# A transformer layer on eight cores: second layernorm's output on VectorE, half of the transposes evicted by ACT, the end's steps reordered

### What is the reference?

```python
# x: (8, 2048, 1024) float32, 16 heads of 64
def attn(x):                              # wq, wk, wv: 1024 x 1024, with biases
    xq, xk, xv = x @ wq.T + bq, x @ wk.T + bk, x @ wv.T + bv
    xq, xk = rope(xq), rope(xk)           # pairs of neighbouring columns rotated
    scores = einsum("bhqd,bhkd->bhqk", q, k) / sqrt(64)
    return einsum("bhqk,bhkd->bhqd", softmax(scores), v)

def ffn(x):                               # one projection 1024 -> 1024
    return fp16(fp8_e4m3(x)) @ fp16(fp8_e4m3(weight)).T + bias

x = layernorm(x + attn(x))
x = layernorm(x + ffn(x))
```

### Which lines change?

The second layernorm's output was one ACT activation with a scale and a bias, the bias `nmr` made by a small VectorE operation; it is now one VectorE `tensor_scalar` (subtract, multiply). The second half of each tile's transposes, evicted by VectorE before except for tiles 14 and 15, is evicted by ACT for all tiles. The steps of the second layernorm's inverse deviation and output move one step ahead for tiles 0 to 11, and in the end the first F job of tile 13 moves from step 512 to 514, and the steps of tiles 12 to 15 change as shown.

```diff
@@ -122,7 +122,7 @@
     for k, t in enumerate(tiles):
         at(BN1, bn[k], t)
         at(YQ, yq[k], t)
-        at(Y1, yq[k] + 1, t)
+        at(Y1, yq[k] + (1 if t < 14 else 2), t)
 
 
 def transpose(t, n):
@@ -174,13 +174,13 @@
 tile(10, 492, 1, 3)
 tile(11, 500, 1, 2)
 tile(12, 506, 1, 2)
-place(("F", 13, 0), 512, 513)
+place(("F", 13, 0), 514, 515)
 place(("F", 13, 1), 515, 516)
 for _t in range(12):
     _n = JEND[JIDX["F", _t, 1]]
-    second(_t, _n + 1, _n + 5, _n + 7)
-second(12, 512, 514, 515)
-second(13, 517, 518, 519)
+    second(_t, _n + 1, _n + 4, _n + 6)
+second(12, 512, 513, 517)
+second(13, 518, 518, 519)
 TAIL = 14
 layernorm1((14, 15), (514, 514), 515, (516, 516))
 for _t in (14, 15):
@@ -188,7 +188,7 @@
 for _k, _t in enumerate((14, 15)):
     for _c2 in range(2):
         place(("F", _t, _c2), 519 + _k, 520 + _k)
-    second(_t, 519 + _k, 520 + _k, 521 + _k)
+    second(_t, 519 + _k, 519 + _k, 520 + _k)
 NEND = 527
 EVAC = {}
 for _j in range(len(JOBS)):
@@ -198,7 +198,7 @@
 
 def on_act(j):
     kind = JOBS[j][0]
-    return (j < FIRST and kind in "KQ" and j != 1) or (kind == "T" and JOBS[j][1] >= TAIL and JOBS[j][2] == 1)
+    return (j < FIRST and kind in "KQ" and j != 1) or (kind == "T" and JOBS[j][2] == 1)
 
 
 def in_scores(j):
@@ -283,7 +283,6 @@
     mv = sb("mv", (128, 8, 2))
     lnv = sb("lnv", (128, 8))
     rstd = sb("rstd", (128, 8))
-    nmr = sb("nmr", (128, 8))
     xr = sb("xr", (128, NT, D))
     xT_at = top[0]
     xT = sb("xT", (128, 4, NC, 512), BF16)
@@ -342,7 +341,7 @@
         sc_done, exp_done, pv_done, nrm = map(sem, ("sc_done", "exp_done", "pv_done", "nrm"))
         wq_dve = sem("wq_dve")
         bn1, rs1, y_ok, yq_ok = map(sem, ("bn1", "rs1", "y_ok", "yq_ok"))
-        bn2, rs2, nm_ok, o_act = map(sem, ("bn2", "rs2", "nm_ok", "o_act"))
+        bn2, rs2, o_ok = map(sem, ("bn2", "rs2", "o_ok"))
         st_out = [sem("st_out%d" % c) for c in range(4)]
         block = ctx.enter_context(nc.Block())
 
@@ -394,7 +393,7 @@
             for q in range(2, NQ):
                 load_wf(q)
             for i in range(NT):
-                e.wait_ge(o_act, i + 1)
+                e.wait_ge(o_ok, i + 1)
                 e.dma_start(out=out_h[i * 128:(i + 1) * 128, :], in_=zf[:, i % 4, :]).then_inc(st_out[i % 4], 16)
             for c in range(4):
                 e.wait_ge(st_out[c], 64)
@@ -570,7 +569,10 @@
                         e.wait_ge(job_mm, j + 1)
                         if JOBS[j][0] == "T":
                             _, t, half = JOBS[j]
-                            e.wait_ge(job_mm, JIDX["F", t - 2, 1] + 1)
+                            if t >= 2:
+                                e.wait_ge(job_mm, JIDX["F", t - 2, 1] + 1)
+                            elif t == 0:
+                                e.wait_ge(wq_dve, 6 * NQ)
                             e.activation(yqT.ap()[:, t % 2, 4 * half:4 * half + 4, :],
                                          bank_of(j).rearrange("p (c t) -> p c t", t=128),
                                          AF.Copy, bias=0.0, scale=1.0).then_inc(act_out, 1)
@@ -589,11 +591,6 @@
                     rstd_of(bn1, 3 * (ts[-1] + 1), ts[0] % 4, len(ts), rs1, 2 * gi)
                 for t in RS2.get(n, ()):
                     rstd_of(bn2, 3 * (t + 1), 4 + t % 4, 1, rs2, 2 * t)
-                for i in OUT.get(n, ()):
-                    s = 4 + i % 4
-                    e.wait_ge(nm_ok, i + 1)
-                    e.activation(zf[:, i % 4, :], zf[:, i % 4, :], AF.Identity,
-                                 bias=nmr[:, s:s + 1], scale=rstd[:, s:s + 1]).then_inc(o_act, 1)
 
         @block.vector
         def _(e):
@@ -791,13 +788,13 @@
                 for i in BN2.get(n, ()):
                     evicted(e, JIDX["F", i, 1])
                     if i >= 4:
-                        e.wait_ge(o_act, i - 3)
+                        e.wait_ge(o_ok, i - 3)
                     bn_tile(zf[:, i % 4, :], 4 + i % 4, bn2, 3 * i)
                 for i in OUT.get(n, ()):
                     s = 4 + i % 4
                     e.wait_ge(rs2, 2 * (i + 1))
-                    e.scalar_tensor_tensor(nmr[:, s:s + 1], mv[:, s, 0:1], -1.0, rstd[:, s:s + 1],
-                                           ALU.mult, ALU.mult).then_inc(nm_ok, 1)
+                    e.tensor_scalar(zf[:, i % 4, :], zf[:, i % 4, :], mv[:, s, 0:1], rstd[:, s:s + 1],
+                                    ALU.subtract, ALU.mult).then_inc(o_ok, 1)
 
     return nc
 
```

### Where does the old version spend its time?

One profiled execution on the slowest core, in us unless ns is written; L12 is line 12 of the kernel. 1 busy time (PEld: TensorE's weight loads), 2 busy tenths in 40 slices (PEclk: granted clock), 3 DMA queues, 4 the chain that ended last, 5 costly groups with the idle time before them and its releaser, 6 DMA issues.

```text
span 680.7 us, 18881 instructions; the slowest of 8 cores (674.8 to 680.7 us)
## 1 busy us (share of the span) xinstructions
PE 605.6 (89%) x6688; PEld 342.7 (50%) x6688; DVE 378.2 (56%) x828; ACT 535.5 (79%) x591; POOL 15.9 (2%) x34
## 2 busy tenths in 40 slices
PE   1799999999999999999999998898798887988844
PEld 0356555665555566655675544454354444544421
DVE  0355477656888882245635466543673439466373
ACT  0154999999999999998777997888698887888622
POOL 4000000000000000000000000000000000000000
PEclk9799999999999999999999997999798988999968
DMA  7999901213231110013000000000000000001012
GB/s 122 173 229 325 207 2 18 63 33 64 44 69 32 34 17 3 2 32 49 2 1 2 1 2 1 5 30 33 32 1 33 32 33 32 2 32 64 34 62 93
DMA packets 10312, 34.80 MB, mean 51 GB/s; under 512 B 1520, under 2 KB 1648, under 8 KB 9328
## 3 DMA queue, kind: packets, MB, share of 16 engines
q0 software_dynamic: 4176, 18.88, 13.8%
q1 hardware_dynamic: 6048, 14.72, 6.4%
HBM read 35.69 MB, written 8.39 MB: 65 GB/s over the span
## 4 chain that ended last, share of the span: by engine, by line
PE 70%; DVE 11%; issue 8%; ACT 7%; DMA 2%; DVEq 1%; ACTq 0%; POOL 0%; POOLq 0%
PE ps_sc L507 18%; PE ps_j L457 16%; PE ps_pv L536 15%; PE ps_j L467 10%; PE ps_j L490 8%; ACT PT L566 7%; DMA xT<-xTc 2%; PE ps_sc L519 2%; DVE bn L718 2%; DVE bn L719 2%; PE ps_j L488 2%; PE ps_j L477 1%; DVE on_s L681 1%; DVE yqT L635 1%; DVE raw L615 1%
## 5 line engine op out<-in xcount | busy, mean ns | idle before, releaser
L566 ACT ACTIVATE PT<-ps_sc 128x1024 bf16<-128x1024 f32 x512 | 501.0, 1023 | 73.8 <-PE ps_sc L507 54.8
L536 PEld LDWEIGHTS ps_pv<-va,PT 128*128 128x128 bf16 x4096 | 189.7, 98 | 73.5 <-issue 9.4
L536 PE MATMUL ps_pv<-va,PT 128*128 128x65 bf16 x4096 | 206.9, 195 | 2.0 <-DVE on_s L681 1.0
L507 PE MATMUL ps_sc<-qT,kT 64*128 64x512 bf16 x896 | 176.6, 390 | 25.0 <-ACT PT L566 18.9
L457 PE MATMUL ps_j<-xT,wk 128*128 128x512 bf16 x256 | 76.9, 391 | 14.5 <-DMA xT<-xTc 14.0
L457 PE MATMUL ps_j<-xT,wq 128*128 128x512 bf16 x256 | 83.5, 397 | 0.1
L467 PE MATMUL ps_j<-wv,xT 128*128 128x256 bf16 x512 | 77.5, 282 | 0.0
L490 PE MATMUL ps_j<-wfq,yqT 128*128 128x512 bf16 x256 | 74.9, 398 | 0.0
L507 PEld LDWEIGHTS ps_sc<-qT,kT 64*128 64x128 bf16 x896 | 44.2, 93 | 58.3 <-issue 36.6
L642 DVE TENSOR_TENSOR zf<-ps_j,xr 128x512 f32<-128x512 f32 x32 | 22.1, 691 | 75.1 <-PE ps_j L490 74.9
L627 DVE TENSOR_TENSOR va<-ps_j,bv_s 128x512 bf16<-128x512 f32 x32 | 22.2, 692 | 64.7 <-PE ps_j L467 46.3
(11 more groups left out here) (65 smaller groups left out, 323.1 us busy)
## 6 DMA issues: line engine op xcount, KB each, us to landing
xr<-x POOLq DMA_DIRECT2D x4, 2048.0 KB, 57.5
out<-zf SPq DMA_DIRECT2D x16, 512.0 KB, 2.6
wst<-wfh SPq DMA_DIRECT2D x16, 256.0 KB, 2.7
xT<-xTc POOLq DMA_DIRECT2D x3, 1024.0 KB, 31.9
wk<-wkg POOLq DMA_DIRECT2D x8, 256.0 KB, 5.6
wq<-wqg POOLq DMA_DIRECT2D x8, 256.0 KB, 11.0
wv<-wvg POOLq DMA_DIRECT2D x4, 512.0 KB, 11.0
xT<-xTc POOLq DMA_DIRECT2D x2, 512.0 KB, 11.5
```

Source lines behind the costliest of these rows:

```text
L507: i = e.matmul(ps_sc[:, n % 2, half * 512:(half + 1) * 512], kT[r0:r0 + 64, g % 2, hp, kt * 128:(kt + 1) * 128], qT[r0:r0 + 64, q_block(2 ...
L536: i = e.matmul(ps_pv[:, half, t * 65:t * 65 + 65], PT[:, n % 4, half * 512 + t * 128:half * 512 + (t + 1) * 128], va[:, g % 2, kt, h * 65: ...
L566: e.activation(PT[:, n % 4, :], ps_sc[:, n % 2, :], AF.Exp, bias=SHIFT, scale=0.125).then_inc(exp_done, 1)
```

### How fast was the old version?

| what | value |
|---|---|
| median of 3 runs | 681.24 us (680.59 to 681.42) |
| profiled execution, its own time | 682.28 us |
| its span, slowest core (core 5) | 680.7 us |
| spans of the 8 cores | 674.8 to 680.7 us |
| mean granted TensorE clock of core 5 | 0.965 |
| busy: PE, VectorE (DVE), ACT | 605.6, 378.2, 535.5 us |

### Faster or slower?

New time over old: 0.9661, so faster.

| | before | after |
|---|---|---|
| median | 681.09 us (680.59 to 681.42) | 658.29 us (656.31 to 658.86) |
| ratio | 1 | 0.9661, 95% interval 0.9639 to 0.9683 |
| spans of the 8 cores | 674.8 to 680.7 us | 652.1 to 654.5 us |
| profiled execution, its own time | 682.28 us | 656.31 us |
| mean granted TensorE clock, cores | 0.965 to 0.971 | 0.978 to 0.983 |

What follows compares the result with a forecast made beforehand. From about 440 us on TensorE sets the pace, with scores, PV and feed-forward jobs. The sum was 681.2 - 16 (stalls) + 2 (clock, short waits) - 4.5 (end) = 663 us, 657 to 671 in 8 of 10 cases.

Steps and rivals of the forecast that it cites:

- TensorE stands still for 16.0 + 7.1 us behind ACT: At the first twelve output steps TensorE idles behind ACT's nmr wait and 1.24 us output; about 16 us come back.
- Take off 2 us for a lower granted clock and new short waits: Loss of 2 us against the gain: lower granted clock, and short waits for statistics asked for a step earlier.
- VectorE about even, the evictions ready in time: VectorE swaps an eviction and nmr for a 0.81 us pass; ACT's 0.60 us evictions are ready before the preceding exponential ends.
- The end, 4.5 us forecast: Gain of some 4.5 us together from the last PV normalisation, the transposes' evictions and the closing outputs.
- An earlier PV normalisation: In the end, the last PV normalisation no longer stands behind a projection VectorE waited 1.50 us for; about 1 us gain.
- Transposes evicted ahead of the normalised rows: In the end, VectorE's transpose evictions precede normalised rows and statistics, taking nearly all of the projection's 2.67 us wait.
- Two shorter outputs at the close: At the close, two outputs of 0.81 us in place of 1.24 us give about 1 us more.
- The rival by which VectorE itself would hold TensorE for as long: VectorE's 0.81 us passes hold TensorE, evictions lengthen ACT, the end's gain is lost: 683 us; slower given 0.03.

### Why was the prediction right?

The forecast was 663 us (657 to 671) with faster as near certain; 658.29 us was measured, a gain of 22.8 us where 18 were forecast. The direction and the cause were right, and one term had the wrong sign.

**The main cause.** Ahead of most of the second-layernorm outputs ACT stopped for a 0.15 us VectorE product that stood late in VectorE's list, the exponentials queued behind it on ACT, and TensorE ran out of free score banks. With the output on VectorE as the only change, the kernel before took 661.8 us instead of 681.4, which is 19.6 of the 22.8 us. With the output left on ACT, passes of 1.24 us and all, but asked for three steps later, it took 661.4 us. So it was mainly the wait that cost the time, and not the engine that makes the output. With the output put back on ACT in the changed kernel the time was 684.2 us, although all the rest of the change stayed.

The pass itself is not free where ACT has no slack. Behind a wait it lengthens the stall: ACT waited 2.68 us and worked 1.24, and TensorE waited 3.88. Without a wait ahead of it, three passes in the kernel with the output back on ACT cost TensorE 0.5 to 0.9 us each.

The Trainium skill's page "Perfetto Trace Analysis" (Optimization Strategy) says to take the engine that one optimises for, find its gaps, and ask which semaphore it waits for there and which instruction updates it. Here that leads from TensorE's 23.4 us to ACT and, one step further, to VectorE's nmr, 17.7 us on that core.

**"TensorE stands still for 16.0 + 7.1 us behind ACT", of which about 16 come back: about right, a little too much.** On core 5, TensorE's idle time in the stage fell by 13.7 us. Its waits for ACT fell from 23.4 to 3.4 us and its waits for VectorE rose from 5.9 to 11.8, 14.1 us net. That the longest stalls would in part turn into waits for VectorE was foreseen, and they did.

**"Take off 2 us for a lower granted clock and new short waits": the step that failed.** The clock did not fall with a busier TensorE, it rose: 0.95 to 0.98 in the stage on core 5, and nearly the same matmuls were busy 5.1 us less (6.0 us by the median of the cores with complete records). The term should have been some 5 to 6 us of gain, not 2 us of loss. Of the new short waits there was one of 1.6 us on VectorE. The two errors partly cancel: 16 - 2 = 14 us were forecast for the stage, and 18.7 were measured.

The trace of the kernel before had it. Ahead of the stall at 574.70 us eight PV matmuls took 0.42 us, behind it 0.62 us. The granted clock was 1.00 from 560 to 574 us and 0.77 from 575 to 582, and within that 0.50 from 576 to 578, which is 1.2 GHz instead of 2.4. This stall was paid for twice, first as idle time and then at the lower level. These are the rows, core 5 before:

```profile
560.00:574.00 14.00, 10.82 (x145) 6.07 (x143) 12.51 (x26) 10.40 (x15) 0.00 (x0) 1.00 0.01 3
575.00:582.00 7.00, 7.00 (x75) 3.81 (x73) 4.37 (x11) 5.99 (x7) 0.00 (x0) 0.77 0.12 47
576.00:578.00 2.00, 2.00 (x25) 1.28 (x22) 1.80 (x4) 1.65 (x3) 0.00 (x0) 0.50 0.00 0
```

The Trainium skill's page "TensorE: Matmul & The Clock Gate" (What's actually happening) says that the throttled level is the default and that activity releases it. These rows agree with it, and by it a stage with less idle time should get more clock and not less. The runs go that way too: with the output on VectorE alone, or three steps later on ACT, the cores' mean clocks were 0.972 to 0.984, and with the output back on ACT they were 0.957 to 0.965, at or below the 0.965 to 0.971 of the kernel before.

**"VectorE about even, the evictions ready in time": right, and worth nothing.** ACT never sat idle before an eviction of an attention-stage transpose. With them back on VectorE the changed kernel took 657.1 us, ratio to before 0.9646 (0.9630 to 0.9663) against 0.9661 (0.9639 to 0.9683): they neither made nor cost a time that can be told.

**The end, 4.5 us forecast: right, 5.4 us measured.** With the old order of the end the changed kernel took 662.8 us, 4.6 us more. The forecast had three parts, and each can be read from a stretch behind the last exponential (medians of the cores):

| stretch | before | output on VectorE alone | changed kernel, old order | changed kernel |
|---|---|---|---|---|
| last exponential to the transposes of tiles 14 and 15 | 11.7 us | 12.9 us | 12.3 us | 10.6 us |
| from there to the first feed-forward product of tile 14 | 4.5 us | 4.5 us | 4.5 us | 2.3 us |
| from there to the end of the span | 18.9 us | 18.0 us | 18.0 us | 16.6 us |

An earlier PV normalisation was to give about 1 us: the first stretch is 1.1 us shorter. Transposes evicted ahead of the normalised rows were to take nearly all of a 2.67 us wait: the second is 2.2 us shorter. Two shorter outputs at the close were to give about 1 us: with the output on VectorE alone the third stretch is 0.9 us shorter. That run gains nothing in the end as a whole, because the passes of tiles 11 and 12, 0.80 us each, then stand ahead of the fp8 copies in VectorE's list in place of two nmr of 0.15 us, and the first stretch is 1.2 us longer. The new order takes that back and shortens the third stretch by another 1.4 us, which the forecast did not have; no run shows which of its steps does that.

The rival by which VectorE itself would hold TensorE for as long (683 us) was wrong by its size: its share was 11.8 us, 5.9 more than before.

### What carries over to other kernels?

When an engine with a fixed order of work waits for a tiny operation of another, look at where that operation stands in the other's list, not at its length: three steps of slack were worth as much here as taking the whole pass off the engine. In a forecast, a long stall of TensorE counts as its idle time and again for the lower clock that follows it; here that added 5 to 6 us to 13.7 us of idle time. Moving the evictions between two engines, neither of which TensorE waited for at that point, was worth nothing by itself; what paid was the removal of the meeting point between them.

### What did the runs show of the hardware?

Less idle time of TensorE went with a higher granted clock: 0.965 to 0.971 on the eight cores before, 0.978 to 0.983 after, and back to 0.957 to 0.965 with the output on ACT again. But idle time alone does not set it. With ACT's output three steps later, all cores had the same waits for ACT, and those with complete records 17.5 to 17.8 us of idle time in the stage. Four of the eight (1, 3, 5 and 6) were granted 1.00 throughout and took 210.0 us for it, and the others were granted 0.98 and took 212.8 to 214.3. So the clock by itself was worth up to 4 us there. Why one core of a run is granted more than another at the same waits, no run here shows, and the split of the gain between idle time (13.7 us) and clock (5.1 us) is that of one core's trace.
